# Own C and rotated B summed by accumulating transfers, output bank seeded by ScalarE

### What does this kernel compute?

```python
zxbcdt = x @ in_proj_w.T                       # z, xBC, dt
xBC = silu(causal_conv(xBC, 4 taps) + conv_b)  # x_ssm, B, C ; B and C complex
theta = clip(theta_base + tanh(x @ theta_w1) @ theta_w2, -pi/2, pi/2)
log_z = complex(-(lambda_base + eta * theta**2) * dt, theta * dt)
A = exp(cumlog[t] - cumlog[s])                 # lower triangle of a chunk
S_intra = einsum('btshk,bshp->bthpk', A * B, x_ssm * dt)
S_total = exp(cumlog) * state + S_intra
y = einsum('bthk,bthpk->bthp', C, S_total).real + x_ssm * D
g = y * silu(z)
g = g * rsqrt(mean(g * g) + 1e-5) * norm_w
return g @ out_proj_w.T
```

### What was edited?

D times x is written by ScalarE into the output bank itself, per chunk, and the matmul with the identity goes. Own C is three products on VectorE in two tiles `own`; the first is stacked by SyncE as before, the second is added to it in `cown_s` by transfers that accumulate, issued by GpSimd. The rotated B goes the same way, from two products of ScalarE, of which the second is made with its rows swapped and one sign turned. The mean square moves from VectorE to ScalarE. `xbc` has three buffers in place of one. The orders of the steps on all five engines differ.

```diff
@@ buffers
-            trig, wave, grow, bpart, bup, cown = (wb(n, [P, 2, GROUPS2, MT]) for n in ("trig", "wave", "grow", "bpart", "bup", "cown"))
+            trig, wave, grow, bpart, bup = (wb(n, [P, 2, GROUPS2, MT]) for n in ("trig", "wave", "grow", "bpart", "bup"))
+            own = [wb(f"own{n}", [P, 2, GROUPS2, MT]) for n in range(2)]
+            minus_end = wb("minus_end", [P, CPM])
-            conv, xbc = wb("conv", [P, XBC_T, MT]), wb("xbc", [P, XBC_T, MT])
-            x_skip = [wb(f"x_skip{b}", [P, PAIRS, MT]) for b in range(2)]
+            conv, xbc = wb("conv", [P, XBC_T, MT]), [wb(f"xbc{n}", [P, XBC_T, MT]) for n in range(XBC_BUFS)]
...
@@ SyncE
                 def stack_bup(m):
...
-                    sp.wait_ge(s["bup"], 2 * (m + 1))
+                    sp.wait_ge(s["bpart"], 2 * m + 1)
                     stack(bup_s[b], bup, MT, bup_landed[b])
...
-                    sp.wait_ge(s["cown"], 2 * (m + 1))
-                    stack(cown_s[b], cown, MT, cown_landed[b])
+                    sp.wait_ge(s["cown"], 3 * m + 1)
+                    stack(cown_s[b], own[0], MT, cown_landed[b])
...
                     load_xn(m + 3)
+                    stack_cin(m + 1)
+                    stack_cown(m + 1)
+                    load_dt(m + 3)
+                    bounce(m + 2)
+                    load_hidden(m + 3)
                     stack_grow(m + 1)
-                    load_hidden(m + 3)
-                    load_dt(m + 3)
-                    stack_cin(m + 1)
-                    stack_bup(m + 1)
-                    stack_cown(m + 1)
-                    bounce(m + 2)
+                    replicate(m + 2)
                     store(m, 0)
-                    replicate(m + 2)
+                    stack_bup(m + 2)
                     store(m, 1)
@@ TensorE
                 def back_turn(m, ch):
...
-                    pe.wait_ge(bup_landed[b], STACK * (m // 2 + 1))
+                    pe.wait_ge(bup_added[b], STACK * (m // 2 + 1))
...
                 def back_scores(m, ch):
...
-                    for landed in (grow_landed, cin_landed, bup_landed, cown_landed):
+                    for landed in (grow_landed, cin_landed, bup_added, cown_added):
...
                 def back_y(m, ch):
...
-                    pe.wait_ge(s["xd"], m + 1)
-                    after(pe, s["gated"], t)
-                    nc.tensor.matmul(bank_y, ident, x_skip[b][:, :, here], start=True, stop=False, skip_group_check=True)
+                    pe.wait_ge(s["xd"], t + 1)
                     pe.wait_ge(s["masked"], 2 * t + 2)
...
                 pe.wait_ge(m_ready, 3)
+                nc.tensor.matmul(bank_y, ident, cst[:, 0:PAIRS * P], start=True, stop=True).then_inc(s["opened"], 1)
                 for m in range(-BEFORE, MACROS):
-                    back_update(m, 0)
+                    front_z_b(m + 1)
                     back_scores(m, 1)
+                    back_y(m, 0)
                     front_turn(m + 1, 0)
                     front_x_a(m + 3)
+                    back_out(m, 0)
+                    front_x_b(m + 3)
+                    back_square_sum(m, 0)
                     front_turn(m + 1, 1)
-                    front_x_b(m + 3)
-                    back_out(m, 0)
+                    back_update(m, 1)
+                    front_x_c(m + 3)
                     back_y(m, 1)
-                    back_square_sum(m, 0)
-                    front_x_c(m + 3)
-                    back_update(m, 1)
+                    back_turn(m + 1, 0)
                     front_theta(m + 3)
-                    back_turn(m + 1, 0)
                     back_out(m, 1)
                     front_z_a(m + 2)
                     back_square_sum(m, 1)
+                    back_update(m + 1, 0)
                     back_scores(m + 1, 0)
-                    front_z_b(m + 2)
-                    back_y(m + 1, 0)
                     back_turn(m + 1, 1)
@@ ScalarE
-                def front_skip(m):
...
+                def back_seed(m, ch):
+                    t = m * TPM + ch
                     act.wait_ge(s["silu"], m + 1)
-                    after(act, s["yout"], TPM * (m - 1))
+                    act.wait_ge(s["opened"], 1)
+                    after(act, s["gated"], t)
                     for q in range(PAIRS):
-                        last = nc.scalar.activation(x_skip[b][:, q, :], xbc[:, q, :], ACT.Copy, scale=c("D", q))
+                        last = nc.scalar.activation(bank_y[:, q * P:(q + 1) * P], xbc[m % XBC_BUFS][:, q, ch * P:(ch + 1) * P], ACT.Copy, scale=c("D", q))
                     last.then_inc(s["xd"], 1)
...
                 def front_bpart(m, row):
...
+                    if row == 0:
+                        after(act, bup_landed[(m + 1) % 2], STACK * ((m + 1) // 2))
+                        nc.scalar.activation(minus_end[:, :], rep[:, 1, CH - 1::CH], ACT.Copy, scale=-1.0).then_inc(s["negend"], 1)
+                        for at in range(CPM):
+                            here = slice(at * CH, (at + 1) * CH)
+                            last = nc.scalar.activation(bup[:, :, :, here].rearrange(pair), grow[:, :, :, here].rearrange(pair), ACT.Copy, scale=rep[:, 0, (at + 1) * CH - 1:(at + 1) * CH])
+                        last.then_inc(s["bpart"], 1)
+                    else:
+                        act.wait_ge(s["negend"], m + 1)
+                        after(act, bup_added[(m + 1) % 2], STACK * ((m + 1) // 2))
+                        for at in range(CPM):
+                            here = slice(at * CH, (at + 1) * CH)
+                            nc.scalar.activation(bpart[:, 0, :, here], grow[:, 1, :, here], ACT.Copy, scale=rep[:, 1, (at + 1) * CH - 1:(at + 1) * CH])
+                            last = nc.scalar.activation(bpart[:, 1, :, here], grow[:, 0, :, here], ACT.Copy, scale=minus_end[:, at:at + 1])
+                        last.then_inc(s["bpart"], 1)
...
+                def back_ms(m, ch):
+                    t = m * TPM + ch
+                    act.wait_ge(s["oproj"], t + 1)
+                    after(act, s["rmsd"], t - 1)
+                    nc.scalar.activation(ms[ch][:, :], bank_o[:, D_MODEL:D_MODEL + 1], ACT.Identity, bias=k("eps"), scale=1.0 / D_INNER).then_inc(s["meansq"], 1)
...
                 for m in range(-BEFORE, MACROS):
+                    back_scale(m + 1, 0)
+                    front_halo(m + 3)
+                    front_z(m + 1, 1)
+                    front_bpart(m + 1, 1)
+                    front_silu(m + 2)
+                    back_square(m, 0)
+                    front_tok(m + 1, 0)
+                    back_scale(m + 1, 1)
+                    back_seed(m, 1)
+                    front_x_a(m + 3)
+                    back_ms(m, 0)
+                    front_tok(m + 1, 1)
+                    front_x_b(m + 3)
+                    front_round(m + 2)
+                    front_x_c(m + 3)
+                    front_exp(m + 2)
+                    back_square(m, 1)
+                    front_trig(m + 2)
+                    back_b(m + 1, 0)
+                    back_seed(m + 1, 0)
+                    back_ms(m, 1)
+                    front_lambda(m + 3)
+                    front_bpart(m + 2, 0)
+                    front_z(m + 2, 0)
+                    back_b(m + 1, 1)
@@ VectorE
                 def front_cown(m):
                     dve.wait_ge(s["cin"], 2 * (m + 1))
-                    nc.vector.tensor_tensor(prod[0][:, :, :, :], b_re, cin[:, :, :, 0:MT], ALU.mult).then_inc(s["bprod"], 1)
-                    nc.vector.tensor_tensor(prod[1][:, :, :, :], b_im, cin[:, :, :, 0:MT], ALU.mult).then_inc(s["bprod"], 1)
-                    dve.wait_ge(s["bprod"], 2 * (m + 1))
                     after(dve, cown_landed[(m + 1) % 2], STACK * ((m + 1) // 2))
-                    nc.vector.tensor_tensor(cown[:, 0, :, :], prod[0][:, 0, :, :], prod[1][:, 1, :, :], ALU.subtract).then_inc(s["cown"], 1)
-                    nc.vector.tensor_tensor(cown[:, 1, :, :], prod[0][:, 1, :, :], prod[1][:, 0, :, :], ALU.add).then_inc(s["cown"], 1)
-
-                @macro
-                def front_bup(m):
...
+                    nc.vector.tensor_tensor(own[0][:, :, :, :], b_re, cin[:, :, :, 0:MT], ALU.mult).then_inc(s["cown"], 1)
+                    after(dve, cown_added[(m + 1) % 2], STACK * ((m + 1) // 2))
+                    b_im_one = rep[:, 1:2, :].broadcast_to([P, GROUPS2, MT])
+                    nc.vector.scalar_tensor_tensor(own[1][:, 0, :, :], b_im_one, -1.0, cin[:, 1, :, 0:MT], ALU.mult, ALU.mult).then_inc(s["cown"], 1)
+                    nc.vector.tensor_tensor(own[1][:, 1, :, :], b_im_one, cin[:, 0, :, 0:MT], ALU.mult).then_inc(s["cown"], 1)
...
-                def back_ms(m, ch):
...
                 for m in range(-BEFORE, MACROS):
-                    front_waves(m + 1)
-                    front_lamdt(m + 2)
                     front_cin(m + 1)
+                    front_conv(m + 2, range(10, 15))
                     back_gate(m, 0)
```

(109 more changed lines are left out.)

### Where does the old version spend its time?

How to read it: one execution, slowest core, us unless ns; L and a number is a source line. 1 busy time by engine, 2 the same in 40 slices (tenths; PEclk the granted TensorE clock), 3 DMA queues, 4 the chain that set the end, 5 groups by cost and what they waited for, 6 DMA issues and landing times.

```text
span 1205.7 us, 26160 instructions
## 1 busy us (share of the span) xinstructions
PE 1059.6 (88%) x8826; PEld 825.6 (68%) x8827; DVE 1019.2 (85%) x1870; ACT 834.6 (69%) x1517; POOL 334.2 (28%) x371
## 2 busy tenths in 40 slices
PE   4772289856799999999999999999999999999896
PEld 2341266634588878788878877787778788878675
DVE  5666932224999999999999999999999999999952
ACT  2451211105988888888888888888888888888750
POOL 1211667700122222222332222223223222222220
PEclk9896589977899999999999999999999999999987
DMA  6994145542444454455455444444554554444440
GB/s 233 357 357 150 29 146 184 184 94 69 137 150 148 151 150 147 151 153 154 148 152 157 150 146 147 154 155 149 158 147 151 151 156 151 145 156 148 131 139 22
DMA packets 144269, 185.53 MB, mean 154 GB/s; under 512 B 20142, under 2 KB 101343, under 8 KB 143760
## 3 DMA queue, kind: packets, MB, share of 16 engines
q1 hardware_dynamic: 113520, 138.31, 33.8%
q0 software_dynamic: 15744, 26.23, 10.7%
q10 hardware_dynamic: 14880, 19.40, 4.5%
HBM read 75.99 MB, written 40.63 MB: 97 GB/s over the span
## 4 chain that ended last, share of the span: by engine, by line
DVE 48%; issue 14%; PE 11%; DMA 1%; ACT 1%; DVEq 1%; SPq 0%; POOL 0%; POOLq 0%; ACTq 0%
DVE conv L1145 13%; DVE att L1231 4%; PE ps L810 3%; DVE g L1249 3%; DVE decay L1178 3%; DVE prod L1204 3%; DVE prod L1203 3%; DVE prod L1214 2%; DVE prod L1213 2%; DVE o_tile L1264 2%; DVE phase L1170 2%; DVE state L1239 2%; DVE lam L1162 2%; DVE cown L1218 2%; PE ps L935 1%
## 5 line engine op out<-in xcount | busy, mean ns | idle before, releaser
L810 PE MATMUL ps<-xn_in,win 128*128 128x256 f32 x1152 | 290.6, 395 | 24.4 <-DMA xn_in<-xnT_d 12.7
L810 PEld LDWEIGHTS ps<-xn_in,win 128*128 128x128 f32 x1152 | 215.2, 196 | 55.7 <-issue 13.4
L1145 DVE SCALAR_TENSOR_TENSOR conv<-x_pre,col,conv 128x256 f32<-128x256 f32 x480 | 195.1, 477 | 16.1 <-ACT conv L977 16.0
L1302 POOL TENSOR_TENSOR state_in<-state,cin_s 128x256 f32<-128x256 f32 x56 | 44.9, 803 | 388.8 <-DVE state L1239 388.8
L935 PE MATMUL ps<-wout,g 128*128 128x256 f32 x512 | 126.0, 390 | 5.0 <-DVE o_tile L1264 4.5
L935 PEld LDWEIGHTS ps<-wout,g 128*128 128x128 f32 x512 | 96.2, 193 | 21.9 <-issue 8.6
L1321 POOL TENSOR_TENSOR rms<-ms,cst 128x1 f32<-128x1 f32 x64 | 46.8, 732 | 220.7 <-DVE ms L1256 220.7
L631 DVE TENSOR_TENSOR r_tiles<-ps,r_expw 128x256 f32<-128x256 f32 x72 | 30.6, 425 | 81.1 <-issue 72.9
L922 PEld LDWEIGHTS ps<-att,x_tok 128*64 128x64 f32 x1024 | 54.6, 137 | 49.6 <-issue 31.8
L977 ACT ACTIVATE conv<-ps,col 128x256 f32<-128x256 f32 x160 | 83.6, 571 | 0.0
L534 PE MATMUL ps<-r_expw,r_tiles 128*128 x288 | 77.2, 413 | 7.0 <-issue 7.0
(11 more groups left out here) (170 smaller groups left out, 2391.8 us busy)
## 6 DMA issues: line engine op xcount, KB each, us to landing
cin_s<-cin SPq DMA_DIRECT2D x128, 129.0 KB, 2.3
rep<-bc_d SPq DMA_DIRECT2D x128, 128.0 KB
grow_s<-grow SPq DMA_DIRECT2D x128, 128.0 KB, 2.1
bup_s<-bup SPq DMA_DIRECT2D x128, 128.0 KB, 2.0
cown_s<-cown SPq DMA_DIRECT2D x128, 128.0 KB, 2.9
expert_d<-r_tiles ACTq DMA_DIRECT2D x18, 512.0 KB, 3.0
xn_d<-r_tokens SPq DMA_DIRECT2D x16, 512.0 KB, 8.4
xnT_d<-r_tiles ACTq DMA_DIRECT2D x16, 512.0 KB, 7.4
```

Of the source, the lines that this page charges most:

```text
L810: last = nc.tensor.matmul(dst, win[:, kt, n * P:(n + 1) * P], xn_in[b][:, kt, :], start=(kt == 0), stop=(kt == KT - 1))
L1145: nc.vector.scalar_tensor_tensor(conv[:, ct, :], x_pre[b][:, ct, tap:tap + MT], c("conv_w", ct * D_CONV + tap), conv[:, ct, :], ALU.mult, ...
```

### What were the times without the change?

| | before |
|---|---|
| median of 3 (lowest, highest) | 1206.72 us (1201.05, 1208.75) |
| profiled execution: its own time, its span | 1208.1 us, 1205.7 us |
| TensorE matmul, busy | 1059.6 us (88%) |
| VectorE | 1019.2 us (85%) |
| ScalarE | 834.6 us (69%) |
| GpSimd | 334.2 us (28%) |
| mean granted TensorE clock | 0.945 |
| share of the chain that ended last | VectorE 48%, issue 14%, TensorE 11% |

### Did it help?

Run time went up by 2.6%.

Over ten executions of each kernel the change takes 1236.01 us against 1205.09 us before: ratio 1.0257, 95% interval 1.0234 to 1.0279. It is slower by 2.6%, where 1185 us was forecast. The profiled execution after has a span of 1234.6 us.

What follows compares the result with a forecast made beforehand. ScalarE was to become the bound: 26.5 us a tile with waits, 1.0 less than before, about -30 us over 31 tiles. With +8 us for filling and draining, 1207 - 30 + 8 = 1185 us, range 1158 to 1215.

Steps and rivals of the forecast that it cites:

- ScalarE as the new bound: Repeating macro tile: ScalarE, at 26.0 to 26.2 us a tile, becomes the bound, with little slack on VectorE and TensorE.
- some tenths: Repeating macro tile: in-order waits cost ScalarE some tenths of a us, giving 26.5 us a tile, 1.0 less than before.
- VectorE was forecast at 24.9 us a tile: VectorE per macro tile: loses rotated B sums, mean squares and part of own C, 27.5 - 2.6 = 24.9 us.
- ScalarE was forecast at 26.0 to 26.2: ScalarE per macro tile: 24.0 us plus 0.7 twice, 0.3 for mean squares, 0.3 for negated column and more starts.
- 0.3 was estimated: ScalarE's half-width instructions of 128 columns, for x by D and the rotated B: an estimated 0.3 us each.
- GpSimd was forecast at 16.4 us a tile: GpSimd per macro tile: eight accumulating issues of about 1.1 us add 9 us to about 7.4; not a bound.
- Filling and draining: Both ends of the pipeline: scores wait for a second transfer behind the first, lengthening them by together about 8 us.
- The strongest rival: Accumulating transfers on GpSimd land after TensorE wants scores: 1.5 us more a tile, 28.0, about 1230 us; slower by over 1%: 0.16.

### Why was the prediction wrong?

**Main cause.** The change is slower because its new order on SyncE puts the transfer of `xn_in` behind the four transfers that stack the rotated B and a store. These five issues take 3.1 us and start only when the buffer of `xn_in` comes free, while TensorE's own new order leaves 4.4 us of other work to cover issue and transfer where there were 6.4. TensorE then waits 2.1 us for it in each tile (59.5 us in 28 tiles), and in 11 of 28 tiles runs at a low granted clock afterwards. With this transfer alone issued ahead of the stacking, the kernel took 1198.25 us instead of 1236.01, which is 0.6% under the kernel before.

**The step that failed.** The forecast summed the load of each engine, named ScalarE as the new bound, and put all waits down as "some tenths": 26.5 us a tile. Measured were 28.56. In them are the wait of 2.1 us and the slow spells behind it, about 0.7 us averaged over the tiles (11 of 28, 1.8 us each). With the transfer early a tile took 27.43 us: the wait was gone, but TensorE now waited 1.1 us a tile for the transfer of the hidden rows, VectorE was busy 26.0 us a tile, and the clock was no higher (0.97 on average, 0.98 in the change). So that edit gave back 1.1 us a tile, and not 2.8. SyncE's list was printed in the diff; the forecast did not read it for what stands behind what, as the transfers take little of any engine's time. These rows of the kernel before, TensorE's and SyncE's, show what was there to be read:

```profile
656.29 1.99 PE L810 MATMUL ps<-xn_in,win 128*128 128x256 f32 x8
664.52 1.89 PE L810 MATMUL ps<-xn_in,win 128*128 128x256 f32 x8
...
659.25 0.59 SPq L713 DMA_DIRECT2D xn_in<-xnT_d  x1
```

Before, TensorE had 6.4 us of other work between the last projection from the buffer (its next instruction starts at 658.13) and the next one (664.52); the transfer was issued at 659.25 and took 4.1 us, so 1.2 us were to spare. In the change 4.4 us of other work are left (649.6 to 654.0), the transfer is issued 3.3 us after the last use instead of 1.1, and takes 3.2: 3.3 + 3.2 - 4.4 is the wait of 2.1 us. Both lists have a part in it: TensorE's new order took away 2.0 us of cover and SyncE's added 2.2 us of delay, and by these figures either one alone would have left a wait of about 0.1 us or none (an estimate). Only SyncE's was undone in a run.

**What held, and what did not quite.** VectorE was forecast at 24.9 us a tile; in the kernel without that wait and without the accumulating transfers it was busy 24.8 (699.91 of 740 us, tiles of 26.24). In the change it was busy 25.6, and 26.0 with the `xn_in` transfer early: instructions that the forecast took at their old length ran longer. In the change it was above all the one that takes the fraction of the phase, 1169 ns on average instead of 681. ScalarE was forecast at 26.0 to 26.2 and was busy 25.6 there and 25.5 in the change. Halves of 128 columns cost 0.29 us from start to start, 0.3 was estimated. GpSimd was forecast at 16.4 us a tile and was busy 15.3, not a bound. That ScalarE would be the bound did not come about: in the change no engine was busy over 92%. With both the wait and the accumulating transfers gone a tile took 26.24 us, close to the 26.5 of the forecast, but in a kernel that leaves those sums out, and with TensorE as busy as ScalarE (192.88 and 193.44 of 200 us).

**Filling and draining.** Forecast was +8 us for a longer way through the two transfers. The part outside the 31 tiles went from 352 to 349 us. Taking the accumulating transfers out shortened it from 349 to 338 us, and from 347 to 342 where `xn_in` was issued early. So they do lengthen it, by 5 to 11 us, and the rest of the change took back more than that.

**The strongest rival.** It said that the accumulating transfers land late and the scores wait, with 1230 us as the price. The number came near for the wrong reason: in the change TensorE has no such wait in the table, and with the transfers taken out the time was 1235.57 us. They are a second limit hidden under the first. With the `xn_in` transfer issued early, taking them out is worth 33.6 us (1198.25 to 1164.68). With both `xn_in` and the hidden rows issued early and all transfers in place, the kernel took 1187.97 us, and there TensorE did wait for own C, 0.8 us in most tiles, about half of what this rival said. That this time is near the forecast of 1185 is luck: its tile was 26.98 us and not 26.5, and its part outside the tiles 346 us and not 360.

What stays open is how the 33.6 us that the accumulating transfers cost, once `xn_in` is early, split. GpSimd's state product took 618 ns (median) before and without the accumulating transfers, and 2039 with them and `xn_in` early; GpSimd waits for the plain transfers to land before it may issue the adding ones (76.9 us in 27 tiles); TensorE's mean clock there is 0.97 against 1.00; and VectorE is busy 26.0 us a tile against 24.8, mostly by the convolution (538 ns on average against 478); that is 1.2 us more, as much as the two tiles differ by. No run took one of these away alone. Nor did a run put TensorE's old order back with the transfer late.

### What carries over to other kernels?

Before work is moved off the fullest engine, read the issue list of transfers as one more engine in order: for each transfer write down when its buffer is free, when it is issued, when it lands and when it is read, and put the transfer with the least time to spare ahead of the others. Do the same again for the engine that reads it: moving its steps changes the time to spare as much as moving the issue does. The Trainium skill, "DMA: Bandwidth & Descriptors", section "Issuing engines are not separate DMA queues", calls the issue time that several issuing engines save "usually small relative to the DMA itself"; here five issues ahead of one transfer took 3.1 us, about as long as the 3.24 us of the transfer itself, and moving it ahead of them brought 38 us. When removing a suspected cost changes nothing, that acquits it only while another wait covers it: test it again once that wait is gone.

### What did the runs show of the hardware?

- A short idle time of TensorE can cost more than itself. Waits of 2.1 us were followed in 11 of 28 tiles by a spell at the lower clock, and these tiles were about 1.8 us longer; in the old kernel with the late transfer, 2.4 us of waiting made a tile 3.8 us longer. With `xn_in` early, waits of 1.1 us on average (up to 2.6) for the hidden rows left the mean granted clock at 0.97.
- An accumulating transfer of 128 KB from SBUF to SBUF, issued by GpSimd, landed after 4.2 to 4.3 us (median), the plain one of the same size issued by SyncE after 2.4 (`bup_s`) and 3.2 us (`cown_s`) in the same stretch. GpSimd spent 1.29 to 1.41 us on an issue, against 1.12 for the accumulating transfer of `x` before.
- GpSimd's product of 128 x 256 elements took 1948 ns (median of 56) in the change, where it follows four such issues in its list, and 618 ns (median of 56) in the same kernel without them. Spans on GpSimd are rough.
- VectorE's convolution instructions of 128x256 took 538 ns on average with the accumulating transfers and `xn_in` early, and 478 ns with the transfers left out. In the change itself they took 475, and the instruction on 128x512 that takes the fraction 1169, against 681 before; that one stayed at 1043 with the transfers left out, so they are not its whole reason.
